# One expert row of each node is added in memory by an indirect transfer; one table is left for the merge

### What is the reference?

```python
x = x + _L0_gnn_ref(_layernorm(x), edge_index, edge_attr_64, ...)

def _L0_ffn_ref(x, Wg, bg, W1, b1, W2, b2):          # E = 8, K = 2, H = 512
    gate_scores = x @ Wg + bg
    _, idx = jax.lax.top_k(gate_scores, K)
    mask = one_hot(idx, E).sum(axis=-2)
    h = gelu(einsum('td,edh->teh', x, W1) + b1)
    y = einsum('teh,ehd->ted', h, W2) + b2
    return einsum('ted,te->td', y, mask)             # sum of two expert rows

x = x + _L0_ffn_ref(_layernorm(x)[None], ...)[0]
x = x + _L1_gnn_ref(_layernorm(x), edge_index, edge_weight, ...)
x = x + _L1_ffn_ref(_layernorm(x)[None], ...)[0]
```

### What was edited?

The table `ys` goes. A table `sums` has 256 spare rows, then `x1` itself, then a region `first_rows`. The region is cleared by 49 transfers (and the spare rows by 2) of 128 KB each from the sync queue, spread over the tiles of `gate_dispatch`. The indirect stores of the first `experts` become additions in memory: a node's second copy is added to its row of `x1`, its first copy to its cleared row of `first_rows`. Results of spare slots go to the 256 spare rows (128 for each buffer) and no longer to a row of their own. `rows_pass` reads two tables where it read three, and leaves out the first of its two additions. Both `x1` and `first_rows` are read by it in node order as before.

```diff
+SPARE = 2 * P
 # rows_pass
-                    if prob is None:
+                    if prob is None and top == 1:
+                        dve.sem_inc(partly, 1)
+                    elif prob is None:
                         nc.vector.tensor_tensor(r0, r0, r[:, u, 1], ALU.add).then_inc(partly, 1)
 # gate_dispatch, sync engine
                     sp.dma_start(own_rows(t), tile_rows(x_in, t)).then_inc(loaded[v], 16)
+                    if t == 0 and cleared:
+                        sp.wait_ge(nulled, 1)
+                    for n in range(t * len(cleared) // TILES, (t + 1) * len(cleared) // TILES):
+                        sp.dma_start(cleared[n], blank[:, 0:D]).then_inc(cleared_done, 16)
             steps(body)
+            if cleared:
+                sp.wait_ge(cleared_done, 16 * len(cleared))
 # experts
                     pool.indirect_dma_start(out=ys, out_offset=bass.IndirectOffsetOnAxis(ap=rows_at[:, n:n + 1], axis=0),
-                                            in_=y[:, u], in_offset=None).then_inc(stored[u], 16)
+                                            in_=y[:, u], in_offset=None, compute_op=ALU.add if accumulate else ALU.bypass).then_inc(stored[u], 16)
...
-                    nc.vector.tensor_scalar(rows_at[:, bass.ds(s, 1)], code, slots[:, bass.ds(s, 1)], None, ALU.max).then_inc(noted, 1)
+                    nc.vector.tensor_scalar(rows_at[:, bass.ds(s, 1)], code, slots[:, u:u + 1] if accumulate else slots[:, bass.ds(s, 1)], None, ALU.max).then_inc(noted, 1)
 # constants and program
-        "rows_id": (CHUNKS0 * P + np.arange(TOP0)[None, None, :] * NODES_PAD + np.arange(TILES)[None, :, None] * P + q[:, None, None]).astype(f),
+        "rows_id": (SPARE + (TOP0 - 1 - np.arange(TOP0))[None, None, :] * NODES_PAD + np.arange(TILES)[None, :, None] * P + q[:, None, None]).astype(f),
-        ys = [c.dram("ys0", [CHUNKS0 * P + TOP0 * NODES_PAD, D], FP32)]
+        sums = c.dram("sums", [SPARE + TOP0 * NODES_PAD, D], FP32)
+        rows["x1"], first_rows = (sums[SPARE + k * NODES_PAD:SPARE + (k + 1) * NODES_PAD, :] for k in range(TOP0))
...
-                          late=late)
+                          late=late,
+                          cleared=[sums[a:a + P, :] for a in range(0, SPARE, P)]
+                          + [tile_rows(first_rows, t) for t in range(TILES)])
...
-            experts(c, "x0", xs[0], ys[0], CHUNKS0, expert, starts, ident, HID0, w1, None, w2, b2, slots=slots, degrees=degrees,
-                    units=Spread(scatter, "x0u", CHUNKS0 // UNITS))
+            experts(c, "x0", xs[0], sums, CHUNKS0, expert, starts, ident, HID0, w1, None, w2, b2, slots=slots, degrees=degrees,
+                    units=Spread(scatter, "x0u", CHUNKS0 // UNITS), accumulate=True)
...
-            rows_pass(c, "m0", rows["x1"], in_order, None, TOP0, x_out=rows["x2"], norm=(eps, dinv, rows["y2"], None, None, agg), in_order=True,
+            rows_pass(c, "m0", rows["x1"], [first_rows], None, 1, x_out=rows["x2"], norm=(eps, dinv, rows["y2"], None, None, agg), in_order=True,
```

More of the change, by code:

```diff
@@ L660, in gate_dispatch @@
 @phase
-def gate_dispatch(c, name, x_in, mv, eps, ident, consts, wg, bg_row, top, chunks, xs, rows_id, expert, starts, w1=None, b1=None, late=()):
+def gate_dispatch(c, name, x_in, mv, eps, ident, consts, wg, bg_row, top, chunks, xs, rows_id, expert, starts, w1=None, b1=None, late=(), cleared=()):
     nc = c.nc
@@ L720, in gate_dispatch @@
         nulled = c.sem(name + "_nulled")
+        cleared_done = c.sem(name + "_cleared_done")
         filled = c.sem(name + "_filled")
@@ L2140, in experts @@
 @phase
-def experts(c, name, xs, ys, chunks, expert, starts, ident, hid, w1, b1, w2, b2, beside=None, slots=None, degrees=None, units=None):
+def experts(c, name, xs, ys, chunks, expert, starts, ident, hid, w1, b1, w2, b2, beside=None, slots=None, degrees=None, units=None, accumulate=False):
     nc = c.nc
@@ L2402, in program @@
         c = Core(nc, ctx)
-        rows = {k: c.dram(k, [NODES_PAD, D], FP32) for k in ("xn0", "x1", "x2", "y2", "x3")}
+        rows = {k: c.dram(k, [NODES_PAD, D], FP32) for k in ("xn0", "x2", "y2", "x3")}
         ids_src = c.dram("ids_src", [EDGES_PAD], BF16)
@@ L2504, in program @@
             agg = c.sb(ctx_g, "agg2", [P, KD, NODES_PAD], FP32)
-            in_order = [ys[0][CHUNKS0 * P + k * NODES_PAD:CHUNKS0 * P + (k + 1) * NODES_PAD, :] for k in range(TOP0)]
-            rows_pass(c, "m0", rows["x1"], in_order, None, TOP0, x_out=rows["x2"], norm=(eps, dinv, rows["y2"], None, None, agg), in_order=True,
+            rows_pass(c, "m0", rows["x1"], [first_rows], None, 1, x_out=rows["x2"], norm=(eps, dinv, rows["y2"], None, None, agg), in_order=True,
                       beside=lambda b: scatter.part(b, "m0", SORTS))
```

### Where does the old version spend its time?

How to read it: one execution, slowest core, us unless ns; L and a number is a source line. 1 busy time by engine, 2 the same in 40 slices (tenths; PEclk the granted TensorE clock), 3 DMA queues, 4 the chain that set the end, 5 groups by cost and what they waited for, 6 DMA issues and landing times. The chain is left out here.

```text
span 4314.6 us, 77176 instructions
## 1 busy us (share of the span) xinstructions
PE 3291.4 (76%) x18935; PEld 2528.7 (59%) x18936; DVE 2391.3 (55%) x5998; ACT 897.5 (21%) x2636; POOL 2290.8 (53%) x2253
## 2 busy tenths in 40 slices
PE   5378787878788885699951666666666699978999
PEld 5245454545454475699940444444444389978998
DVE  6677787878887374577764444444444362222222
ACT  0123233333333151122210000000000024432332
POOL 0177777777776447444452777777777600120111
PEclk9689898989899975899975777777777699989999
DMA  2644444454544175222247333333333532321221
GB/s 100 204 126 128 130 128 132 127 133 127 134 129 113 64 209 193 62 65 63 63 150 257 106 105 106 106 106 106 106 106 106 93 116 92 109 89 53 55 55 45
DMA packets 448051, 485.07 MB, mean 112 GB/s; under 512 B 184553, under 2 KB 360730, under 8 KB 447066
## 3 DMA queue, kind: packets, MB, share of 16 engines
q0 software_dynamic: 106192, 274.75, 21.5%
q1 hardware_dynamic: 218352, 107.07, 9.9%
q10 hardware_dynamic: 123290, 100.72, 7.8%
HBM read 388.51 MB, written 93.76 MB: 112 GB/s over the span
## 5 line engine op out<-in xcount | busy, mean ns | idle before, releaser
L1763 POOL DMA_INDIRECT e_rows<-xn,e_rec x832 | 917.8, 1103 | 474.7 <-DMA e_rec<-rec 240.5
L1844 PE MATMUL e_pa<-e_rows,e_pick 128*128 x1928 | 712.8, 526 | 516.7 <-DVE e_pick L1788 507.3
L1763 POOL DMA_INDIRECT e_rows<-y,e_rec x868 | 823.4, 949 | 356.1 <-issue 212.9
L1844 PEld LDWEIGHTS e_pa<-e_rows,e_pick 128*128 128x128 f32 x1928 | 461.2, 259 | 767.9 <-issue 697.1
L1844 PE MATMUL e_pa<-e_msg,e_pick 128*128 128x256 f32 x1856 | 582.6, 440 | 203.0 <-DVE e_msg L1784 201.6
L1844 PEld LDWEIGHTS e_pa<-e_msg,e_pick 128*128 128x128 f32 x1856 | 346.7, 208 | 413.7 <-DVE e_msg L1784 243.7
L1788 DVE TENSOR_SCALAR e_pick<-node_ids,e_rec 128x128 f32 x964 | 296.1, 372 | 474.9 <-SPq L1719 265.7
L2244 PE MATMUL x_po<-w,x_ht 128*128 x1744 | 403.1, 379 | 0.0
L952 POOL DMA_INDIRECT xs<-g_rows,g_place x147 | 141.6, 963 | 456.3 <-DVE g_place L797 374.4
L1541 ACT ACTIVATE so_pick_lo<-iota,so_minus_lo 128x128 bf16<-128x128 f32 x832 | 249.8, 388 | 613.0 <-PE so_py L1556 435.5
L1833 PE MATMUL e_pe<-w_edge,e_attr 64*128 64x256 f32 x1856 | 355.1, 462 | 2.1 <-DVE so_moved L1090 2.1
(11 more groups left out here) (305 smaller groups left out, 4825.5 us busy)
## 6 DMA issues: line engine op xcount, KB each, us to landing
e_attr<-in_attr_pairs ACTq DMA_DIRECT2D x464, 64.0 KB
x_x<-xs SPq DMA_DIRECT2D x56, 258.0 KB
e_rows<-y,e_rec POOLq DMA_INDIRECT x868, 2.7
x_x<-xs SPq DMA_DIRECT2D x106, 130.0 KB
so_ids<-ids_src ACTq DMA_DIRECT2D x64, 208.0 KB
e_rows<-xn,e_rec POOLq DMA_INDIRECT x832
m_r<-ys SPq DMA_DIRECT2D x14, 896.0 KB
w<-in_L_ffn_Wd ACTq DMA_DIRECT2D x8, 1024.0 KB, 5.4
```

Of the source, the lines that this page charges most:

```text
L1763: pool.indirect_dma_start(out=rows[:, u, k], out_offset=None, in_=table, in_offset=bass.IndirectOffsetOnAxis(ap=rb[:, u, k, row_word:row_w ...
L1844: last = nc.tensor.matmul(pa[u % 2][:, 0:D], pick[:, u % 2, k], moving, start=k == 0, stop=k == PAIR - 1)
```

### What were the times without the change?

| | |
|---|---|
| median of 3 runs | 4327.06 us (4319.71 to 4327.37) |
| the profiled execution | 4316.41 us, span 4314.6 us |
| TensorE matmul busy | 3291.4 us (76%) |
| VectorE busy | 2391.3 us (55%) |
| GpSimd busy | 2290.8 us (53%) |
| ScalarE busy | 897.5 us (21%) |
| moved by DMA | 485.07 MB, mean 112 GB/s |

### What was expected?

Transfers were taken to bound the merging pass, GpSimd's chain of transfers dispatch, and TensorE the experts. 16 us saved, less 2 in dispatch and 1 in the experts, gave 13 us and 4314 us, range 4303 to 4332.

### Faster or slower?

Change in run time: -0.23%.

The kernel after takes 4313.62 us (median; 4307.46 to 4318.34), the kernel before, timed beside it, 4324.09 us. The ratio is 0.9977 (95% interval 0.9971 to 0.9984): faster by 0.23%, some 10 us, between 7 and 12.5.

The account below looks back on a forecast made before the run.

Parts of the forecast that it names:

- The pass is bound by its transfers before: Merging pass: bound by transfers, with DMA engines full at 354 GB/s in its 88 us and VectorE busy for 65 us.
- VectorE, with 14 us of additions less, does not become the limit, and 16 us are saved: Merging pass: VectorE loses 14.2 us of additions, would have 51 us of work, should not limit; 16 us saved.
- the sum by bytes: Merging pass: a group moves four tables instead of five, so 6.4 MB of 32.1 go, 18 us at 354 GB/s.
- The transfers run on at the rate of before: Merging pass: the 6.4 MB no longer moved were priced at the old 354 GB/s, 18 us.
- the near tie: Merging pass: DMA engines and VectorE nearly tie, which takes part of the 18 us and leaves 16 us saved.
- Dispatch costs 2 us, through its first group: Dispatch: 51 clears, 6.7 MB, added; GpSimd's transfers run nearly back to back, so only its first group's delay counts, about 2 us.
- In the experts the additions stay hidden, and cost 1 us at the phase's end: First experts: TensorE is busy all the time and hides the additions in memory, with 1 or 2 us at the end.
- A plain store lands after 3.7 us, and an addition after 5 to 6: First experts' stores: a landing takes 3.7 us; an addition must read the row, add and write, 5 to 6 us.
- The buffers leave 7.1 us: First experts: a buffer is rewritten after 8.5 us, its store issued about 1.3 us after writing, so landing may take 7.1 us.

### Why the forecast time came out, and which steps missed

The forecast was 4314 us, 13 us below the kernel before; measured was 4313.62, with a gain of 7 to 12.5 us against the kernel timed beside it. That the two times agree within half a microsecond is luck in part: the kernel before came out 3 us lower in the second timing (4324.09 after 4327.06 us), and the gain was 10 us and not 13. **The main cause of the gain is the merging pass: it reads two tables of 6.4 MB where it read three and leaves out 14 us of VectorE's additions, and took 67.8 us where it took 82.0 from its first load to its last addition.** Point by point:

- *The pass is bound by its transfers before.* Right. With the addition of the two tables left out of the kernel before and all bytes kept, the pass took 81.1 us and the kernel 0.9998 of before.
- *VectorE, with 14 us of additions less, does not become the limit, and 16 us are saved.* Right for this change. In the kernel after the DMA engines have a share of 1.07 in the pass, and had 1.08 before, while VectorE is busy for 45.7 of 67.8 us. The size was 14.2 us between the two profiled executions; over four executions with the short pass (65.4 to 67.8 us) and two with the old one (82.0 and 83.6 us) it is 16.4 us. The tie was closer than I had thought. With the second table left unread and the addition kept, the pass took 74.3 us, as VectorE waited for no load after the first group and its chain of a group (10.3 to 10.7 us) set the pace. So the bytes alone were worth 7.7 us, and the sum by bytes holds only because the addition went too.
- *The transfers run on at the rate of before.* I priced the bytes at 354 GB/s and took 2 us off for the near tie; the lower rate of the profiled execution costs about 4. From the first to the last addition of `x1`, the kernel before and then the kernel after (the last two figures are DMA share and GB/s):

```profile
2239.10:2309.90 70.80, 0.00 (x0) 0.00 (x0) 60.25 (x152) 1.81 (x6) 16.60 (x13) 0.50 1.10 370
...
2242.70:2301.20 58.50, 0.00 (x0) 0.00 (x0) 45.71 (x144) 1.81 (x6) 18.94 (x15) 0.50 1.09 345
```

  In the kernel after, two of the six groups in that stretch take 11.8 and 12.7 us, where the chain of VectorE and of ScalarE's square root needs 8.25 us in the fastest. The trace of ScalarE shows what VectorE waits for there, start and duration in us (ACTq is its issue of transfers; first the first group, then the two slow ones, then the last):

```profile
2244.78 0.49 ACTq L335 DMA_DIRECT2D x<-m_z  x1
...
2262.36 5.34 ACTq L335 DMA_DIRECT2D x<-m_z  x1
2267.83 0.30 ACT L346 ACTIVATE m_sd<-m_mv,eps 128x7 f32<-128x7 f32 x1 [11.35 <-issue]
2271.35 4.22 ACTq L350 DMA_DIRECT2D y<-agg  x2
2275.81 4.57 ACTq L335 DMA_DIRECT2D x<-m_z  x1
2280.51 0.30 ACT L346 ACTIVATE m_sd<-m_mv,eps 128x7 f32<-128x7 f32 x1 [12.38 <-issue]
...
2303.26 0.40 ACTq L335 DMA_DIRECT2D x<-m_z  x1
```

  The store of `x2` is issued by ScalarE ahead of the square root. Its issue takes 5.34 and 4.57 us in these two groups, 0.49 in the first and 0.40 in the last, and VectorE waits for the root 3.72 and 4.56 us, where it waits 0.37 in the first. The other three executions with the short pass have the same two slow groups (issues of 4.91 and 5.06, 4.24 and 5.49, 5.77 and 4.04 us). So late in the chain the full DMA engines bind through an issue that blocks an engine, and not through a late load. Another order of the two was not tried, and it could hardly get back the 7.5 us that these two groups take beyond the others: six groups at 8.25 us would need some 408 GB/s for the same bytes (an estimate, 345 x 58.5 / 49.5). At the 370 GB/s of before the stretch would be about 4 us shorter.
- *Dispatch costs 2 us, through its first group.* Right in place, and short in size: 3.5 to 4 us. With the clears put behind all loads, the start of GpSimd's chain went back from 31.8 to 28.3 us after the first load, VectorE waited 2.0 us for the first loads in place of 7.5, and nothing else in the phase moved.
- *In the experts the additions stay hidden, and cost 1 us at the phase's end.* Right. TensorE is busy 445.5 of the 447.8 us from the first store to the last; with the stores of the kernel after made plain, adding nothing, the stretch was 447.0. Most of these 0.8 us is that the last store starts 2.1 us after its rows are written in place of 1.6; up to the next phase's first load the kernel after lost 0.3 us against the plain stores.
- *A plain store lands after 3.7 us, and an addition after 5 to 6.* Wrong in both, and the first through a misread row: the 3.7 us printed under the tile `y` are those of the second experts' stores, and the trace has no landing times for the first. Made to show by a wait for the store just before, a plain store lands within 2.9 us of its issue and an addition in 4.1. The buffers leave 7.1 us, so 3 us were to spare, more than I gave it. The guess of 5 to 6 us came from no row, so there was luck in forecasting that the additions stay hidden.
- *The stretch from the pass to the next gathers, which the sum left out.* From the pass's last addition to the first gather the kernel before took 34.7 us and the kernel after 36.4. Over all executions it is 34.7 to 35.7 us for four with the old tables and 35.8 to 36.4 for four with the new one, 0.9 us between the means. The cause is open; no run was made for it.

The steps add up to 16.4 less 3.9, 0.3 and 0.9, or 11 us, by means over executions, within the 7 to 12.5 us that were timed. The forecast of 13 was above it, as dispatch was priced 2 us too low and the last stretch not at all.

The addition is not free of cost, it is hidden. The queue of GpSimd's transfers from 1760 to 2230 us, in packets, MB and share of the 16 engines, in the kernel before and after:

```profile
q0 software_dynamic: 8448, 14.55, 8.8%
...
q0 software_dynamic: 18624, 14.55, 27.6%
```

The Trainium skill ("DMA: Bandwidth & Descriptors", "SWDGE vs HWDGE vs iDMA") says that adding during a transfer can be had from GpSimd's software queue only. No run here tried another engine; the store was on GpSimd already, so the change put no more on it than the 0.8 us more of each issue. The Trainium skill ("DMA: Bandwidth & Descriptors", "Rules for kernel authors") also says that an addition reads its destination and writes it later with nothing holding the bytes in between. No run here puts that to the test, as each row that the merging pass reads gets exactly one addition, after its own clear or store has landed.

### What carries over to other kernels?

Where a pass has its DMA engines full and another engine busy for three quarters of it, work out both paces of a group before crediting saved bytes: here leaving out the bytes alone was worth 7.7 us, leaving out the addition alone nothing clear of the scatter, and the two together 14.2. An addition in memory by a scatter that was there anyhow is close to free while the phase's limit is TensorE and the buffer isn't wanted sooner than some 5.4 us after it is written; when each write of a buffer had to wait for the addition just before, a chunk took 5.44 us in place of 4.26, and the kernel 4435 us. Put the clears of its table where another engine's chain is already running, not among the loads of the first group: that alone took the start of GpSimd's chain from 31.8 back to 28.3 us after the first load.

### What did the runs show of the hardware that I had not expected?

- An indirect store of 128 rows of 1 KB that adds takes GpSimd 1.75 us (1.57 to 2.07) where a plain one takes 0.96, and about three times the share of the DMA engines (27.6% against 8.8% for the queue, which holds another 100 or so small stores too), with 18,624 packets where there were 8,448. Over the whole stretch of these stores the DMA engines were at 0.41 with the additions and at 0.21 with plain stores in the same kernel.
- Even so it is through only 4.1 us after its issue, at least 1.2 us more than a plain store, read from how long a write that waits for it is held up.
- The issue of an 896 KB store from ScalarE took from 0.40 us to 5.34 us in one pass, and held the activation behind it. It was 0.40 us in the last group, where no more loads were under way. The DMA share alone does not tell the rest: it was 1.10 to 1.12 in the five groups between the first and the last, and the issue took 1.35, 5.34, 4.57, 1.74 and 2.85 us. What decides it is open.
